# A vision tower's last slots: an order of their own, an earlier routing choice, and scores over four PSUM banks

## What was changed

Slots 67 and 68 get lists of their own on TensorE, VectorE and ScalarE (`ebbing`). Slots 76 to 78 get their own on TensorE and ScalarE (`lone`). In the drained slots the step `choose` runs at the end of the slot in which its batch is routed (slot 69) and no longer behind the first two maxima of the next. The scores of images 62 and 63 alternate between the banks E0 and M0, with waits to match. The arithmetic is the same.

```diff
--- before.py
+++ after.py
@@ -96,6 +96,7 @@
 IMGS, TURNS = 4, 8
 HEAD = 3
 DRAINED = B + ADDED
+LONE = B + MAXED
 
 
 def tower(nc, ins, out):
@@ -213,6 +214,10 @@
         def batch_of(b):
 
             return b.round * (RING // BATCH) + b.ring // BATCH + 1
+
+        def score_bank(b, k):
+
+            return M0 if b.i + MIXING >= LONE and k % 2 == 1 else E0
 
         @block.sync
         def _(sp):
@@ -597,18 +602,21 @@
             def key_scores(b, k):
                 if k == 0:
                     pe.wait_ge(top_ready, b.i + 1)
-                if b.has(1) or k >= 1:
+                if b.i + MIXING >= LONE:
+                    pe.wait_ge(m_read, 8 * B)
+                    pe.wait_ge(exp_done, 8 * b.i + 2 * (k - 1 if k >= 1 or b.i + MIXING > LONE else k))
+                elif b.has(1) or k >= 1:
                     pe.wait_ge(exp_done, 8 * b.i + 2 * k)
-                kt, g = k % 2, k // 2
+                kt, g, bank = k % 2, k // 2, score_bank(b, k)
                 for j in range(2):
                     for side in range(2):
                         rows = slice(side * SIDE, (side + 1) * SIDE)
-                        nc.tensor.matmul(ps[0:T, E0 + side, j * SP:(j + 1) * SP],
+                        nc.tensor.matmul(ps[0:T, bank + side, j * SP:(j + 1) * SP],
                                          pick_rows[rows, 2 * g + j, :], top_rows[b.ring % 2][rows, :],
                                          start=True, stop=False)
                     for side in range(2):
                         rows = slice(side * SIDE, (side + 1) * SIDE)
-                        last = nc.tensor.matmul(ps[0:T, E0 + side, j * SP:(j + 1) * SP],
+                        last = nc.tensor.matmul(ps[0:T, bank + side, j * SP:(j + 1) * SP],
                                                 stack[b.ring % 4][rows, 2 * g + j, 1, kt * T:(kt + 1) * T],
                                                 stack[b.ring % 4][rows, 2 * g + j, 0, :], start=False, stop=True)
                         if j == 1:
@@ -687,7 +695,29 @@
                     (route_logits, routing), (turn_top, topped), (project_v, topped), (project_out, ending),
                     (key_scores, mixing, 3), (max_scores, maxed, 3),
                 ]
-                for step, b, *which in filling if n.i < MAXED else draining if n.i >= DRAINED else plan:
+                ebbing = [
+                    (mix_values, ending, 0), (mix_values, ending, 1), (key_scores, mixing, 0),
+                    (max_scores, maxed, 0), (turn_normed1, turned), (attend_out, added), (row_mix, ending),
+                    (project_z, turned), (max_scores, maxed, 1), (key_scores, mixing, 1), (turn_mixed, ending),
+                    (scores, turned), (project_qk, projected), (max_scores, maxed, 2), (key_scores, mixing, 2),
+                    (turn_top, topped), (route_hidden, routing), (project_v, topped), (project_out, ending),
+                    (weigh, turned), (max_scores, maxed, 3), (key_scores, mixing, 3), (turn_normed2, added),
+                    (route_logits, routing),
+                ]
+                lone = [
+                    (mix_values, ending, 0), (mix_values, ending, 1), (key_scores, mixing, 0), (key_scores, mixing, 1),
+                    (row_mix, ending), (turn_top, topped), (project_v, topped), (key_scores, mixing, 2),
+                    (turn_mixed, ending), (key_scores, mixing, 3), (project_out, ending),
+                ]
+                if n.i < MAXED:
+                    plan = filling
+                elif n.i >= LONE:
+                    plan = lone
+                elif n.i >= DRAINED:
+                    plan = draining
+                elif n.i > B + PATCHED - 1:
+                    plan = ebbing
+                for step, b, *which in plan:
                     if b.exists():
                         step(b, *which)
             run_slots(slot, ENDING)
@@ -902,11 +932,16 @@
                     plan = [(choose, choosing), (add_attention, added), (tokens, patched), (measure, patched),
                             (mask_scores, turned), (route_relu, routing), (route_bias, routing),
                             (normalise2, added), (low_halves, projected)]
+                if n.i > B + PATCHED - 1:
+                    plan = [(maximum, maxed, 0), (maximum, maxed, 1), (choose, choosing), (normalise, ending),
+                            (maximum, maxed, 2), (add_attention, added), (maximum, maxed, 3), (mask_scores, turned),
+                            (route_relu, routing), (maximum, maxed, 4), (low_halves, projected), (maximum, maxed, 5),
+                            (route_bias, routing), (finish, ending), (maximum, maxed, 6), (maximum, maxed, 7), (split_top, maxed)]
                 if n.i >= DRAINED:
-                    plan = [(maximum, maxed, 0), (maximum, maxed, 1), (choose, choosing), (maximum, maxed, 2),
+                    plan = [(maximum, maxed, 0), (maximum, maxed, 1), (maximum, maxed, 2),
                             (maximum, maxed, 3), (normalise, ending), (route_relu, routing), (low_halves, projected),
                             (maximum, maxed, 4), (route_bias, routing), (maximum, maxed, 5), (finish, ending),
-                            (maximum, maxed, 6), (maximum, maxed, 7), (split_top, maxed)]
+                            (maximum, maxed, 6), (maximum, maxed, 7), (split_top, maxed), (choose, routing)]
                 for step, b, *which in plan:
                     if b.exists():
                         step(b, *which)
@@ -993,7 +1028,7 @@
                 act.wait_ge(e_done, 8 * b.i + c + 1)
                 if b.has(1):
                     act.wait_ge(pv_done, 2 * b.i - (1 if c < 4 else 0))
-                nc.scalar.activation(prob[:, c, :], ps[0:T, E0 + c % 2, 0:CHUNK], ACT.Exp,
+                nc.scalar.activation(prob[:, c, :], ps[0:T, score_bank(b, c // 2) + c % 2, 0:CHUNK], ACT.Exp,
                                      scale=DK ** -0.5).then_inc(exp_done, 1)
 
             def top_row(b):
@@ -1039,7 +1074,17 @@
                 if n.i < MAXED:
                     plan = [(keep_h0t, patched), (keep_x1t, turned), (keep_z, turned), (pack, arrived, 0), (pack, arrived, 1),
                             (route_exp, routing), (high_halves, projected), (keep_u, turned), (keep_x2t, added)]
-                if n.i >= DRAINED:
+                if n.i > B + PATCHED - 1:
+                    plan = [(keep_mix, ending), (exponent, mixing, 0), (keep_x1t, turned), (exponent, mixing, 1),
+                            (keep_z, turned), (exponent, mixing, 2), (keep_mixed_t, ending), (exponent, mixing, 3),
+                            (high_halves, projected), (exponent, mixing, 4), (top_row, topped), (exponent, mixing, 5),
+                            (keep_v, topped), (keep_u, turned), (route_exp, routing), (exponent, mixing, 6), (exponent, mixing, 7),
+                            (keep_x2t, added)]
+                if n.i >= LONE:
+                    plan = [(keep_mix, ending), (exponent, mixing, 0), (exponent, mixing, 1), (top_row, topped),
+                            (exponent, mixing, 2), (exponent, mixing, 3), (keep_v, topped), (keep_mixed_t, ending), (exponent, mixing, 4),
+                            (exponent, mixing, 5), (exponent, mixing, 6), (exponent, mixing, 7)]
+                elif n.i >= DRAINED:
                     plan = [(exponent, mixing, 0), (exponent, mixing, 1), (keep_mix, ending), (exponent, mixing, 2),
                             (exponent, mixing, 3), (high_halves, projected), (exponent, mixing, 4), (keep_mixed_t, ending),
                             (route_exp, routing), (top_row, topped), (exponent, mixing, 5), (exponent, mixing, 6),
```

## The program it belongs to

```python
h = tokens(x)                                   # 196 patches @ W + b, a class token, positions: 197 x 128
h = h + linear_attention(layernorm(h))          # decaying state, written as masked scores
x = layernorm(h)
logits = relu(x.mean(axis=1) @ r_w1 + r_b1) @ r_w2 + r_b2
sel = argmax(softmax(logits))                   # one of three sets (8, 4 or 1 key heads) per image
q, k, v = x @ wq[sel], x @ wk[sel], x @ wv[sel] # 8 heads of 16
h = h + softmax(q @ k.T / sqrt(16)) @ v @ wo[sel]
```

## The kernel as it stood

| what | value |
|---|---|
| median of 3 runs | 818.92 us (818.77 to 820.72) |
| the profiled execution | 817.79 us, span 816.1 us |
| TensorE busy (matmul) | 772.3 us, 95% |
| TensorE busy (weight load) | 651.1 us, 80% |
| ScalarE busy | 602.4 us, 74% |
| VectorE busy | 579.3 us, 71% |
| GpSimd busy | 399.1 us, 49% |
| share of the chain that ended last: TensorE, VectorE, ScalarE | 86%, 3%, 2% |

### One profiled run, no edit

One profiled execution on the slowest core, in us unless ns is written; L12 is line 12 of the kernel. 1 busy time (PEld: TensorE's weight loads), 2 busy tenths in 40 slices (PEclk: granted clock), 3 DMA queues, 4 the chain that ended last, 5 costly groups with the idle time before them and its releaser, 6 DMA issues.

```text
span 816.1 us, 25687 instructions
## 1 busy us (share of the span) xinstructions
PE 772.3 (95%) x8496; PEld 651.1 (80%) x8496; DVE 579.3 (71%) x1842; ACT 602.4 (74%) x1364; POOL 399.1 (49%) x954
## 2 busy tenths in 40 slices
PE   3687899999999999999999999999999999988996
PEld 2576688888888888888888888888888888876774
DVE  3246777778777777777778777877777777777771
ACT  3466478877888778777877888788878887656664
POOL 1467555555546555544555555554645555442000
PEclk9899999999999999999999999999999999999998
DMA  6556555555555555555455545555555555322320
GB/s 141 150 149 171 174 165 167 143 158 171 166 146 151 168 172 147 153 167 173 140 158 172 168 137 160 173 162 148 155 174 166 148 151 160 114 92 92 121 72 16
DMA packets 138704, 120.53 MB, mean 148 GB/s; under 512 B 12606, under 2 KB 138446, under 8 KB 138574
## 3 DMA queue, kind: packets, MB, share of 16 engines
q1 hardware_dynamic: 136898, 118.34, 49.5%
q10 hardware_dynamic: 1676, 0.57, 0.4%
HBM read 30.99 MB, written 6.46 MB: 46 GB/s over the span
## 4 chain that ended last, share of the span: by engine, by line
PE 86%; DVE 3%; SPq 2%; ACT 2%; issue 2%; DMA 2%; POOL 1%; ACTq 1%; POOLq 1%; DVEq 0%
PE ps L433 12%; PE ps L629 11%; PE ps L578 9%; PE ps L606 8%; PE ps L611 6%; PE ps L549 4%; PE ps L658 4%; PE ps L563 4%; PE ps L507 3%; PE ps L640 3%; PE ps L499 3%; PE ps L478 3%; PE ps L550 2%; PE ps L519 2%; PE ps L594 2%; PE ps L473 2%
## 5 line engine op out<-in xcount | busy, mean ns | idle before, releaser
L855 DVE TENSOR_REDUCE top<-ps 99x2 f32<-99x394 f32 x512 | 265.3, 559 | 103.2 <-PE ps L578 102.8
L996 ACT ACTIVATE prob<-ps 99x396 f32<-99x396 f32 x512 | 234.0, 497 | 72.6 <-PE ps L611 71.9
L934 ACT ACTIVATE packed<-img 84x686 f32<-84x686 f32 x128 | 178.2, 1400 | 0.9 <-DMA img<-in_x 0.9
L433 PE MATMUL ps<-cols,w_tok 126*128 126x196 f32 x640 | 123.4, 338 | 8.6 <-DMA cols<-packed 7.6
L606 PE MATMUL ps<-top_rows,pick_rows 64*99 64x198 f32 x1024 | 120.6, 267 | 2.1 <-ACT prob L996 1.4
L433 PEld LDWEIGHTS ps<-cols,w_tok 126*128 126x128 f32 x640 | 111.6, 195 | 10.2 <-DMA cols<-packed 8.6
L611 PE MATMUL ps<-stack 64*99 64x198 f32 x1024 | 113.6, 253 | 0.0
L606 PEld LDWEIGHTS ps<-top_rows,pick_rows 64*99 64x99 f32 x1024 | 85.1, 162 | 28.8 <-issue 22.2
L578 PE MATMUL ps<-stack 64*99 64x198 f32 x1024 | 103.6, 280 | 2.5 <-DVE top L855 2.4
L629 PE MATMUL ps<-prob,v_ones 99*32 99x198 f32 (+1 forms) x2048 | 101.6, 334 | 0.3 <-ACT prob L996 0.2
L367 POOL TENSOR_SCALAR xhat<-h,mv,rstd 99x128 f32<-99x128 f32 x114 | 89.7, 795 | 5.9
(11 more groups left out here) (148 smaller groups left out, 1555.9 us busy)
## 6 DMA issues: line engine op xcount, KB each, us to landing
stack<-qk SPq DMA_DIRECT2D x256, 198.0 KB, 2.5
img<-in_x SPq DMA_DIRECT2D x192, 150.1 KB
cols<-packed SPq DMA_DIRECT2D x128, 160.8 KB
cols<-packed SPq DMA_DIRECT2D x64, 128.6 KB
out<-h SPq DMA_DIRECT2D x64, 49.5 KB
out<-h SPq DMA_DIRECT2D x64, 49.0 KB
w_rows<-in_L_tok_W SPq DMA_DIRECT2D x1, 294.0 KB, 3.2
sets<-in_L_ffn_wo SPq DMA_DIRECT2D x3, 64.0 KB
```

What stands on the lines that cost most here:

```text
L433: last = nc.tensor.matmul(ps[:, CY, 0:N * N], w_tok[0:KROWS, s, :], cols[b.ring % 2][:, :, s, :], start=(s == 0), stop=(s == STEPS - 1))
L855: nc.vector.tensor_reduce(top[:, c // 4, first:first + 2], columns, AX.X, ALU.max, negate=True).then_inc(m_read, 1)
L934: last = nc.scalar.activation(packed[b.ring % 2][:, first:end, :], img[b.ring % IMGS][:, :].rearrange("p (x w) -> p w x", w=P)[:, first:en ...
L996: nc.scalar.activation(prob[:, c, :], ps[0:T, E0 + c % 2, 0:CHUNK], ACT.Exp, scale=DK ** -0.5).then_inc(exp_done, 1)
```

## A guess before measuring

The prediction took the kernel near its end to be bound by TensorE, running its slots in order, and by single waits interrupting them. Gains of 2.5, 0.7 and 0.8 us sum to 4.0: 818.9 - 4.0 = 814.9 us, range 812.5 to 817.8.

## Timing with the edit

New time over old: 0.9969, so close to no change.

| | before | after |
|---|---|---|
| median of 22 runs each | 819.94 us (817.14 to 823.92) | 817.49 us (815.15 to 820.88) |
| ratio, 95% interval | 1 | 0.9969 (0.9958 to 0.998) |
| profiled execution, span | 817.79 us, 816.1 us | 817.70 us, 815.7 us |
| TensorE, VectorE, ScalarE busy | 95%, 71%, 74% | 95%, 71%, 74% |

The kernel became 2.5 us faster (0.0031 x 819.94), with an interval of 1.6 to 3.4 us. The two profiled executions differ by only 0.4 us in their spans. The reason lies ahead of the change: slot 67 began at 716.73 us before and at 719.84 us after, though the code up to there is the same. So the stretches behind that point are compared, each by itself.

The account below looks back on a forecast made before the run.

Parts of the forecast that it names:

- The choice: Image 60's routing choice, moved behind the previous slot's last work: gain 2.5 us, or 1.0 if the clock still drops.
- The slots without patches: Two slots without patches: the projection fills the gap in VectorE's sequence up to the fourth maximum; gain 0.7 us.
- how the kernel could become slower: Both slots without patches: new order's waits bring half-clock stretch of 1.8 us, choice gains only 1.0: 821.5 us; slower 0.05.
- The end: Last images: four banks let scores and exponentials overlap, ScalarE idles behind both value mixes; gain 0.8 us of a possible 2.5.

## Looking back

### Why the prediction was right in sum, and where its terms were off

The main cause of the measured 2.5 us (1.6 to 3.4): the new order with four banks at the end (3.0 us in the trace) and the early choice with the clock that no longer fell behind it (2.5 us) gained 5.5 us, and the new lists of the two slots without patches (67 and 68) took 2.1 us of it back. The prediction had 4.0 us as 2.5 for the choice, 0.7 for the lists and 0.8 for the end. The direction was right, but only the first term was right by itself; that the total came near is luck, since the errors of the other two nearly cancelled. The forecast time of 814.9 us was 2.6 us too low: about 1.5 us of gain did not come, and the kernel before had a median of 819.94 us in these 22 runs and not the 818.92 of the first three.

**The choice: 2.5 us forecast, 2.52 in the trace.** The prediction said that the wait of 1.82 us of the query-key projection goes, that the first two maxima then stand behind the choice and make TensorE wait twice for under 1 us, and that the clock no longer falls. This shows, with one wait in place of two: slots 69 and 70 (the choice falls into them) went from 19.22 to 16.70 us, the choice began 1.2 us earlier in its slot (1.0 forecast), the projection no longer waits for weights, the second scores for the maxima wait 0.57 us, and the granted clock is 1.00 in place of 0.91. With the early choice alone the kernel took 816.61 us against 820.23, 3.0 us less (1.6 to 4.3).

**What the clock had to do with it** is only half settled. With the old lists in slots 67 and 68 and the choice late, the clock fell behind the wait in both profiled executions (the two slots took 19.22 and 19.20 us). With the new lists and the choice late, the same wait of 1.82 us brought no fall in the one profiled execution, and the two slots took 17.74 us. So of the 2.5 us about 1.0 belongs to the wait and 1.5 to the clock. The prediction took the fall to belong to the wait; that is not shown. What differs ahead of the wait is the order of slots 67 and 68, and not by less idle time: TensorE was idle 4.05 us there with the new lists and 2.40 with the old. Whether the order kept the clock up, or the moment at which the wait came, was not tried apart; if it was the order, then the early choice is worth only the 1.0 us of its wait once the new lists are there. The Trainium skill, in "TensorE: Matmul & The Clock Gate", "What's actually happening", says that the clock gate goes by how busy the engine has been recently, and that its observation does not start with the kernel, so that the moment of a change varies between runs. The traces fit this but do not test it: behind one and the same wait the granted clock fell to 0.50, which is 1.2 GHz, in two executions and stayed at 1.00, 2.4 GHz, in a third, which had other lists ahead of the wait.

**The slots without patches: 0.7 us of gain forecast, 2.1 us of loss measured.** This is the step that failed, and it failed in every execution: 22.72 to 22.74 us in three with the new lists, 20.61 to 20.64 in four with the old. The prediction followed VectorE, whose sequence to the fourth maximum is as long as before, and counted what the projection fills into its gap. It did not follow the step that the new lists put last: the normalised image is turned at the end of TensorE's slot and copied at the end of ScalarE's, behind two exponentials of 0.50 us, and the next slot's first step, the value mix, writes the bank that this copy reads. So TensorE waited 1.02 us at the start of each of the next two slots. With the turn moved ahead of the last scores and the copy ahead of the last two exponentials, the wait fell from 2.0 to 0.2 us and the two slots from 22.74 to 20.82 us; with the old lists they took 20.64. The next two slots took 0.37 us more. A wait of 0.58 us of the masked scores for the copy of the turned mix came in as well. The expected gain itself was partly there: the waits on VectorE fell from 2.3 to 1.1 us.

The prediction named the wait for the turned mix, but only in its sentence on how the kernel could become slower, and the half clock that it feared there did not come (granted clock 1.00 over both slots). Its sum for that case, 821.5 us, leaves out the 0.8 us of the end without saying so; its 0.7 us of idle time in the first slot stands in no row that it names, but the trace bears it out (10.59 us, TensorE busy 9.87).

**The end: 0.8 us forecast, 2.99 measured.** The mechanism was right, scores and exponentials taking turns in two banks, and overlapping in four. The term was mis-sized because the prediction set the idle piece of ScalarE behind both value mixes against most of the gain. That piece is there, 1.00 us in slot 77, with another of 0.51 us, but they stand in place of 2.1 us in a slot before (0.21, 0.71, 0.70 and 0.48 us ahead of four exponentials or pairs of them); and TensorE's own waits for exponentials, 1.2 us in the end before, are gone. With the end alone changed the kernel took 817.06 us against 820.23, 3.2 us less (1.6 to 4.8). With two banks in the same new order it took 827.89 us and the end 25.92 us, so the new order gains nothing without the banks: by itself it would have lost 5.7 us. What four banks give in the old order was not tried. 0.7 us of the 2.99 can be the clock instead: in the kernel before it had fallen to 0.50 for the last 2.5 us, and the same old end took 19.55 us in place of 20.25 in an execution where it had not. The Trainium skill, in "PSUM — Partial Sum Buffer", "Summary: rules for kernel authors", asks for another bank where PSUM is read while a matmul runs; the trace agrees in this kernel, whose semaphores keep scores out of a bank that is still read: TensorE waits 5.5 us for the exponentials in the end with two banks in the new order, and not at all with four.

**Where the trace's 3.4 us and the measured 2.5 us part.** The three stretches fell by 3.41 us in one pair of executions, at the edge of the interval of the runs (3.4 us is its end). If the clock falls in some executions of the kernel before and not in others, the mean gain is smaller; this is not shown. With the old lists put back and the other two parts kept, the trace gave 5.0 us and the runs 3.9 (1.6 to 6.1). That the runs of either kernel spread by about 6 us, and that slot 67 began anywhere from 716.7 to 720.8 us in executions with the same code up to there, keeps the runs from telling.

### What to carry to other kernels

When steps of a software pipeline are put in another order, follow the last step of each engine's list into the first step of the next slot, and ask which bank that step writes and who still reads it: here a copy that moved behind two exponentials of 0.50 us cost 1.02 us in each of two slots. Placing two score blocks side by side paid here only with a bank pair for each (17.26 us for the end against 25.92, and 20.25 in the old order with one pair). Where one change has several parts, read each part's own stretch, since the sum was near the forecast here while two of its three terms were not.

### What the runs showed of the hardware that was not expected

A wait of 1.82 us of TensorE was followed by a fall of the granted clock to 0.50, or 1.2 GHz, in two executions (a mean of 0.80 from 750 to 755 us in one, 0.73 from 752 to 758 us in the other), worth 1.5 us, and by no fall in a third. In the end with two banks, where waits of 0.98, 0.77 and 1.21 us followed each other at 798, 801 and 803 us, the granted clock fell to half as well, and the value mix of 1.7 us at full clock took 2.28 us in this fall and 2.87 us in the next.
